# Input tiles 5 to 7 requested behind the first weight column, a new order of early products, a new order in ScalarE's slots, half of one addition on GpSimd, and more zero matmuls

**Profile.** How to read it: one execution, slowest core, us unless ns; L and a number is a source line. 1 busy time by engine, 2 the same in 40 slices (tenths; PEclk the granted TensorE clock), 3 DMA queues, 4 the chain that set the end, 5 groups by cost and what they waited for, 6 DMA issues and landing times.

```text
span 615.2 us, 9660 instructions; the slowest of 8 cores (612.1 to 615.2 us)
## 1 busy us (share of the span) xinstructions
PE 590.2 (96%) x3325; PEld 297.6 (48%) x3372; DVE 409.1 (66%) x692; ACT 240.7 (39%) x455; POOL 75.1 (12%) x112
## 2 busy tenths in 40 slices
PE   8699999999999999999999999999999999999992
PEld 8568444444444444444444455554444444444442
DVE  4765687777777687886100246888888746887565
ACT  2512134433333333433001377877876332433111
POOL 1211100010110100010211132222222000000000
PEclk9899999999999999999999999999999999999997
DMA  8996999999999999997899694495653893352215
GB/s 259 255 224 175 177 183 203 194 183 196 212 215 197 198 220 216 211 187 132 113 169 170 117 183 112 103 248 130 122 118 79 227 291 57 95 179 78 94 69 136
DMA packets 54114, 103.47 MB, mean 168 GB/s; under 512 B 35633, under 2 KB 35633, under 8 KB 50225
## 3 DMA queue, kind: packets, MB, share of 16 engines
q0 software_dynamic: 9216, 33.56, 36.5%
q1 hardware_dynamic: 42674, 60.90, 36.0%
q10 hardware_dynamic: 2176, 8.39, 4.9%
HBM read 111.21 MB, written 16.79 MB: 208 GB/s over the span
## 4 chain that ended last, share of the span: by engine, by line
PE 80%; DVE 6%; issue 4%; DMA 4%; ACT 3%; POOL 1%; DVEq 1%; SPq 0%; ACTq 0%; POOLq 0%
PE pF L864 50%; PE pF L957 17%; PE pF L932 9%; DMA xbuf<-x_att 4%; PE pF L882 2%; ACT Ebuf L415 1%; DVE xr L669 1%; POOL Ebuf L368 1%; DVE cols L530 1%; DVE cols L672 1%; DVE cols L684 1%; PE pF L913 1%; DVE aTT L662 1%; PE pF L900 1%; ACT zb L448 1%
## 5 line engine op out<-in xcount | busy, mean ns | idle before, releaser
L864 PE MATMUL pF<-aT,wqb 128*128 128x512 bf16 x1424 | 313.9, 379 | 1.7
L864 PEld LDWEIGHTS pF<-aT,wqb 128*128 128x128 bf16 x1456 | 141.9, 98 | 168.7
L932 PE MATMUL pF<-wpq,qT 128*128 128x512 bf16 x497 | 114.6, 379 | 2.6 <-ACT qT L440 1.8
L957 PE MATMUL pF<-kq,xqT 128*128 128x512 bf16 x496 | 107.2, 379 | 0.0
L957 PEld LDWEIGHTS pF<-kq,xqT 128*128 128x128 bf16 x496 | 48.5, 98 | 58.5
L932 PEld LDWEIGHTS pF<-wpq,qT 128*128 128x128 bf16 x512 | 48.7, 98 | 56.1 <-issue 3.2
L405 ACT ACTIVATE wkz<-wkf 128x2048 f32<-128x2048 f32 x16 | 59.1, 3693 | 33.0 <-DVE wkf L632 33.0
L326 POOL DMA_DIRECT2D wqb<-wqkv x48 | 25.9, 540 | 241.4 <-PE pF L864 225.4
L415 ACT ACTIVATE Ebuf<-pF,cols 128x128 bf16<-128x128 f32 x128 | 45.2, 366 | 15.4 <-DVE cols L646 15.4
L368 POOL TENSOR_TENSOR Ebuf<-Ebuf,cols 128x512 bf16<-128x512 bf16 x32 | 35.1, 1098 | 112.1 <-DVE cols L655 112.1
L714 DVE SCALAR_TENSOR_TENSOR tt<-pF,cols,bqb 128x512 f32<-128x512 f32 x31 | 23.2, 749 | 32.0 <-PE pF L957 32.0
(11 more groups left out here) (74 smaller groups left out, 491.1 us busy)
## 6 DMA issues: line engine op xcount, KB each, us to landing
wqb<-wqkv POOLq DMA_DIRECT2D x48, 512.0 KB, 13.6
wkf<-wk SPq DMA_DIRECT2D x16, 1024.0 KB, 10.6
xbuf<-x_att SPq DMA_DIRECT2D x8, 1024.0 KB, 20.4
kq_spill<-kqr SPq DMA_DIRECT2D x16, 512.0 KB, 8.7
wpq<-wp POOLq DMA_DIRECT2D x16, 512.0 KB, 16.1
xr<-x_res ACTq DMA_DIRECT2D x8, 1024.0 KB, 6.9
kq<-kq_spill SPq DMA_DIRECT2D x4, 2048.0 KB, 11.0
out<-xr SPq DMA_DIRECT2D x7, 1024.0 KB, 4.7
```

Source lines behind the costliest of these rows:

```text
L864: mm = tn.matmul(pF[QBANK[j]][:, :], wqb[e % NW][:, 128 * c:128 * (c + 1)], aT[:, 8192 * h + 512 * c: 8192 * h + 512 * (c + 1)], start=(c ...
L932: mm = tn.matmul(pF[SLOTB[f % 3]][:, :], sT[:, 2048 * b + 128 * m: 2048 * b + 128 * (m + 1)], wpq[u][:, 512 * m:512 * (m + 1)], start=(m = ...
L957: mm = tn.matmul(pF[y % 4][:, :], xqT[:, 2048 * k + 128 * c: 2048 * k + 128 * (c + 1)], w[:, c, :, :], start=(c == 0), stop=(c == NC - 1))
```

**Old kernel.**

- time, median of 3 runs: 617.05 us (616.29 to 617.06)
- time of the profiled execution: 616.8 us
- its span (core 0, the slowest; cores 612.1 to 615.2): 615.2 us
- TensorE matmul busy: 590.2 us (96%)
- VectorE busy: 409.1 us (66%)
- ScalarE busy: 240.7 us (39%)
- GpSimd busy: 75.1 us (12%)
- granted TensorE clock, mean of the cores' values: 0.990 to 0.997
- DMA moved: 103.47 MB, mean 168 GB/s

**Reference program.**

```python
x = x + attn(layernorm(x))        # qkv = a @ w_qkv.T; 16 heads; softmax over heads (i, j) of each token
                                  # axes transposed (heads before tokens), then @ w_proj.T
z = layernorm(x)
y = relu(fake_quant8(z, per row) @ fake_quant8(kernel, per column) + fake_quant8(bias))
out = x + fake_quant8(y, per row)
```

**Patch.** SyncE requests input tiles 5 to 7 only when weight column 0 has landed. TensorE takes the products of tile 4 and of whole jobs in another order around the transposes of tiles 5 to 7, and VectorE evacuates the transposed tile 4 before the statistics of tile 5. More zero matmuls run at the start: 172 for 144, then 36, 36 and 30 for 32, 32 and 12. In the slots, ScalarE copies an attention product in the slot in which it ends, between the exponentials and the mask, and computes rstd after the mask; the first scores run behind half of the first slot's job. The addition for tile 6 near the end is cut in two: VectorE adds columns 0 to 1023, GpSimd multiplies and adds the others, and the store waits for both.

```diff
--- before.py
+++ after.py
@@ -222,6 +222,8 @@
         @blk.sync
         def _(sync):
             for t in range(NT):
+                if t == 5:
+                    sync.wait_ge(S_("wL0"), 16)
                 inc(sync.dma_start(xbuf[t][:, :],
                                    d_xatt[128 * t:128 * (t + 1), :]),
                     f"xL{t}", 16)
@@ -281,6 +283,8 @@
 
             def out_store(k):
                 sync.wait_ge(S_("yR"), k + 1)
+                if k == NT - 2:
+                    sync.wait_ge(S_("yRg"), 1)
                 inc(sync.dma_start(
                     d_out[128 * k:128 * (k + 1), :].rearrange(
                         "p (h c) -> p h c", h=2), xr_tile(k)), "oS", 16)
@@ -374,6 +378,14 @@
                     g.wait_ge(S_("qMM"), JIDX[(NE - TAILE + n, 1)] + 1)
                     wp_load(3, n)
 
+            k = NT - 2
+            g.wait_ge(S_("yZ"), k + 1)
+            h1 = xr_half(k, 1)
+            h = inc(g.tensor_scalar(tt[k % 3][:, 1024:2048], y_int(k)[:, 1024:2048],
+                                    cc(C_SY[k]), None, ALU.mult), "gS")
+            wt(g, h)
+            inc(g.tensor_tensor(h1, h1, tt[k % 3][:, 1024:2048], ALU.add), "yRg")
+
         @blk.scalar
         def _(s):
             def norm(t):
@@ -491,24 +503,24 @@
                 if j in (NQ - 5, NQ - 3):
                     mask((j - NQ + 5) // 2)
             for sl in range(NS + 2):
-                if sl >= 3 and sl - 3 < NG:
-                    st_evac(sl - 3)
                 if 1 <= sl <= TAILE and (NQ + sl - 1) % 2 == 1:
                     q_evac(NQ + sl - 1)
                 b, r = (sl - L0) // LP, (sl - L0) % LP
                 if 0 <= b < NT:
                     if r < 2:
                         l_center(b, r)
-                    if r == 0:
-                        l_rstd(b)
                     if 3 <= r < 5:
                         l_round(b, r - 3)
                 if sl < NG:
                     exps(sl)
+                if 2 <= sl < NG + 2:
+                    st_evac(sl - 2)
                 if sl < NG and sl % 4 == 3:
                     xres_load(sl // 4)
                 if sl + 2 < NG:
                     mask(sl + 2)
+                if 0 <= b < NT and r == 0:
+                    l_rstd(b)
                 r = sl - Y0 - 5
                 if r in (3, 4):
                     y_round(r - 3)
@@ -721,6 +733,12 @@
                         "vS")
                 wt(v, h)
                 scale_of(cc(C_YM[k % 2]), cc(C_SY[k]), cc(C_RY[k]), "yS")
+
+            def y_add_half(k):
+                v.wait_ge(S_("yZ"), k + 1)
+                h0 = xr_half(k, 0)
+                inc(v.scalar_tensor_tensor(h0, y_int(k)[:, 0:1024], cc(C_SY[k]), h0,
+                                           ALU.mult, ALU.add), "yR")
 
             def y_add(k):
                 v.wait_ge(S_("yZ"), k + 1)
@@ -742,8 +760,8 @@
             at_evac(3)
             norm(4)
             q_evac(0)
+            at_evac(4)
             stats(5)
-            at_evac(4)
             norm(5)
             at_evac(5)
             stats(6)
@@ -810,7 +828,7 @@
                 if r >= 8 and r % 4 == 0 and r // 4 < NT - 2:
                     y_add(r // 4)
                 if sl == NS - 2:
-                    y_add(NT - 2)
+                    y_add_half(NT - 2)
             k = NT - 1
             for h2, (f0, f1) in enumerate(LASTF):
                 v.wait_ge(S_("yMM"), 4 * NT + h2)
@@ -989,11 +1007,11 @@
                               aTT[0][:, 0:128], start=True, stop=True)
 
             tn.wait_ge(S_("vZ"), 1)
-            warm(144)
+            warm(172)
             tn.wait_ge(S_("cL"), 16)
             for t in range(3):
                 a_transpose(t)
-                warm(32 if t < 2 else 12)
+                warm(36 if t < 2 else 30)
 
             q_tiles(0, 0, 3, 0, 12)
             a_transpose(3)
@@ -1003,32 +1021,31 @@
             a_transpose(4)
             q_part(1, 8, NC)
             q_tiles(4, 0, 1)
+            q_part(2, 0, NC)
             q_tiles(5, 0, 1)
-            q_part(2, 0, 8)
+            q_tiles(6, 0, 1)
+            q_part(3, 0, 8)
             a_transpose(5)
-            q_part(2, 8, NC)
-            q_tiles(6, 0, 2)
-            q_tiles(4, 1, 2)
-            q_tiles(5, 1, 2)
-            q_part(3, 0, 8)
+            q_part(3, 8, NC)
+            q_tiles(7, 0, 1)
+            for j in range(4, 8):
+                q_tiles(j, 1, 2)
             a_transpose(6)
-            q_part(3, 8, NC)
-            q_tiles(7, 0, 2)
-            q_tiles(4, 2, 3)
-            q_tiles(5, 2, 3)
+            for j in range(4, 8):
+                q_tiles(j, 2, 3)
             a_transpose(7)
-            q_tiles(6, 2, 3)
-            q_tiles(7, 2, 3)
             for j in range(4, 8):
                 q_tiles(j, 3, 4)
             for j in range(8, NQ):
                 q_part(j, 0, NC)
 
             for sl in range(NS):
-                if sl < NG:
+                if 1 <= sl < NG:
                     scores(sl)
                 for half in range(2):
                     c0, c1 = 8 * half, 8 * half + 8
+                    if sl == 0 and half == 1:
+                        scores(0)
                     if sl < P0:
                         q_part(NQ + sl, c0, c1)
                     elif sl < Y0:
```

**Forecast.** TensorE was taken as the bound, busy 590.2 of 615.2 us. Terms 0.44 + 1.0 + 0.9 + 1.5 + 0.3 summed to 4.1 us, taken as 3.4 for other waits: 613.6 us, range 611.8 to 615.8.

**Effect.** Change in run time: +1.2%.

The changed kernel is slower: its ratio to the kernel before is 1.0122, 95% interval 1.0100 to 1.0143, with 624.08 and 624.81 us for the changed kernel against a median of 617.0 us. (Executions in which the cores of one die were granted a lower clock are left out here and in the experiments: two of the changed kernel, 717.83 and 727.32 us, were such.) The profiled execution took 624.08 us, its spans are 618.4 to 622.5 us, and core 1 is the slowest. On this core TensorE is busy for 597.9 us, against 590.2 us on core 0 before; these totals do not show where the time went, so the start, the slots and the tail are read apart.

The account below looks back on a forecast made before the run.

Parts of the forecast that it names:

- The new order has about 6 us of other products in front of their transposes.: Start: tiles 5 to 7 land later, but about 6 us of other TensorE products ahead of their transposes cover that.
- a win of 1.4 us at the start: Start: 0.44 us from evacuating tile 4 before tile 5's statistics, plus 1.0 us from weight column 0 and tile 4 landing sooner.
- Held back on all cores, it should bring column 0 and tile 4 forward: Start: some 0.8 MB of tile 5 ran ahead, 3 us of transfer; holding it back wins a part, estimated 1 us.
- more zeros change little: Start: additional zero matmuls have little effect, because the wait at 18.30 us is ScalarE's.
- The way to the other side: Start: late tiles 5 to 7 make VectorE's chain stall the last transposes by 5 us, giving 618.5 us; chance of slower 0.09.
- Slots: Slots: half a job in front covers the first scores' 0.9 us wait; of 1.8 us waiting for ScalarE's copy, some 1.5 goes.
- Tail: Near the end: halving VectorE's 2.34 us addition lets the last evacuation start earlier, winning about 0.3 us.

**Why the prediction was wrong.**

I predicted 613.6 us, faster than the 617.0 before; the kernel went to 624.1 to 624.8. The main cause is one evacuation. TensorE's new order brings the first products of job 7 forward, into the PSUM bank that job 2 had used, while VectorE's order still has the evacuation of job 2 behind the evacuation of tile 5 and the statistics and normalization of tile 6. On the slowest core TensorE stood for 4.83 us, and then ran 80 matmuls in 6.95 us at a granted clock of 0.54 to 0.61, where they take 4.6 us at the full one. With that evacuation alone moved ahead of the evacuation of tile 5, the kernel took 618.1 us: one line gives back about 6 of the 7.4 us lost.

- **"The new order has about 6 us of other products in front of their transposes."** This is the step that failed: it was to cover the later landing of tiles 5 to 7, and I put the waits that the new order makes itself at nothing. I forecast a win of 1.4 us at the start, and the stretch from the first product to full rate, where TensorE runs whole jobs without a break, grew by 10.0 us: 7.1 us of idle time and 2.7 us of slower work. The 6 us were there (the transpose of tile 5 moved from 40.8 to 46.6 us), and none of these transposes waited; the products behind them did. I had compared TensorE's work with the arrival of input tiles, but not each product's two other conditions: a free bank, and the place of the instruction that frees it in another engine's order. The bank was in the code (job number modulo 5), and so was the order of VectorE. The Trainium skill, "TensorE: Matmul & The Clock Gate", section "Architectural detail: the array is 16× 32×32, not 1× 128×128", calls the queues of VectorE and ScalarE strict FIFO; the trace agrees: the evacuation had its data at about 43.1 us and started at 53.19, behind work of tiles 5 and 6.
- **"Held back on all cores, it should bring column 0 and tile 4 forward"**, by an estimated 1 us, and **"more zeros change little"**. From its request to its landing weight column 0 took 12.4 to 12.5 us in the four kernels with the late request and 13.0 to 13.8 in the three with all requests at once, and it landed at 24.9 to 25.9 us for 26.0 to 26.7 (medians of the cores). So it did come sooner, by up to the size that I had estimated. Tile 4 did not: its statistics began at 26.6 to 27.5 us either way. And TensorE got only a part of it: on seven of the eight cores the first product no longer waited for the column but followed the 30 zeros in front of it (12 before), 0.3 to 1.2 us after the landing, where it had started 0.3 to 0.4 us after it. Between the kernel before and the changed one nothing of it shows: the first product started at 26.37 and at 26.36 us. How much fewer zeros would give was not run.
- **The late request itself** cost nothing that showed in the new order: 624.9 us without it, 624.1 to 624.8 with it. With the old order put back and the request still late, the evacuation of tile 4 stood behind the statistics of tile 5, TensorE waited 5.23 us for it, and the kernel took 620.0 us, against 614.8 with the request and the zeros put back too.
- **The way to the other side** that I named, late tiles, was not the way it went; with all eight tiles requested at once the 4.83 us wait stood unchanged. But its chain, about 5.5 us of VectorE for each tile, does explain a part of the rest. The new order transposes tile 5 at 46.6 us and no longer at 40.8, VectorE starts on tile 6 only behind its evacuation, and the last products follow their own transposes with nothing between. With the evacuation of tile 6 moved early as well as that of job 2, the stretch to full rate was still 38.3 us, against 34.3 before. Of this, 0.84 us is a wait for VectorE's normalization of tile 7, and twice 1.25 us are waits for ScalarE's evacuation behind the transposes of tiles 6 and 7; on three of the eight cores 64 matmuls at a low clock (5.36 us for 3.73) came on top. How much of it a better order of TensorE would win back was not tried.
- **Slots, forecast 0.9 + 1.5 us**, for the first scores and for ScalarE's copies. Right: 2.0 us. The waits for ScalarE's copies fell from 1.8 to 0.4 us and the one before the first scores vanished.
- **Tail, forecast 0.3 us.** Right in kind: the last evacuation starts 0.28 us earlier after the last FFN part. The median tail shrank by 0.7 us; the rest lies behind the last store's issue, where waits for its landing vary from core to core (2.5 to 4.9 us before, 2.5 to 2.8 after, but up to 4.4 in other kernels with the same tail), and which part of it the change made stays open.
- With the slots and the tail changed alone, the kernel took 614.8 us, 0.39% faster. The two later parts of the change were worth about what I said; the sum failed by the start.

**What to carry to other kernels.**

When one engine's order is changed, go through the instructions that free its buffers, and look up where each stands in the order of the engine that runs it: products that are moved forward need the evacuation of the old tenant of their bank moved forward too. Give TensorE other products between a transpose and the products that read it: the kernel before had them at tiles 6 and 7 and none of the two waits of 1.25 us. And price a wait of several microseconds on TensorE with the slow matmuls that follow: here 4.8 us of waiting cost 7.2 on the slowest core.

**What I had not expected of the hardware.**

- After waits of 4.83 and 5.23 us TensorE's matmuls ran slow for some microseconds (80 in 6.95 us for 4.6, 32 in 3.57 for 1.95). After shorter waits it went either way within one execution: behind 2.4 to 2.6 us, 64 matmuls took 5.3 to 5.4 us on three cores and 3.73 on five; and behind 0.84 and 1.25 us with a transpose between, 5.36 on three cores and 3.73 on five.
- Holding back 3 MB of input requests on every core shortened the way of the weight column from request to landing by 0.5 to 1.4 us (12.4 to 12.5 us for 13.0 to 13.8), and brought the input tile that was under way with it no sooner.
- GpSimd needed 2.85 + 3.43 us for the half tile that VectorE adds in 1.28 us. The Trainium skill, "GPSIMD Engine Reference", section 3.1, gives 4497 ns for a tensor_tensor addition of 2048 float32; half of it would be an estimated 2.2 us by that page. The addition of 1024 took 3.43 us here, with VectorE at work beside it, and the measurement decides.
